# GpSimd's clamp of the distances: one instruction with a minimum and an add, or two instructions

## The diff under test

The clamp computes min(distance, a) + b with two per-partition scalars. Before, one tensor-scalar instruction did both operations. Now one instruction writes the minimum over the distances in place, GpSimd waits for its own semaphore, and a second instruction adds. Nothing else is changed.

```diff
+        s_bound = sem("p_bounded")
...
-                    nc.gpsimd.tensor_scalar(neg[:, h], dist, kn[:, 1:2], kn[:, 7:8], ALU.min, ALU.add).then_inc(s_neg, 1)
+                    nc.gpsimd.tensor_scalar(dist, dist, kn[:, 1:2], None, ALU.min).then_inc(s_bound, 1)
+                    pool.wait_ge(s_bound, at + 1)
+                    nc.gpsimd.tensor_scalar(neg[:, h], dist, kn[:, 7:8], None, ALU.add).then_inc(s_neg, 1)
```

## The computation

```python
def b_splines(x, grid, k):
    x = x[..., None]
    bases = ((x >= grid[:-1]) & (x < grid[1:])).astype(x.dtype)
    for j in range(1, k + 1):
        left = (x - grid[:-(j + 1)]) / (grid[j:-1] - grid[:-(j + 1)])
        right = (grid[j + 1:] - x) / (grid[j + 1:] - grid[1:-j])
        bases = left * bases[..., :-1] + right * bases[..., 1:]
    return bases

def kan_layer(x, grid, w_base, w_spline):
    base = jax.nn.silu(x) @ w_base.T
    bases = b_splines(x, grid, K)
    spline = jnp.einsum('nig,oig->no', bases, w_spline)
    return base + spline
...
h = kan_layer(xf, grid, w1_base, w1_spline)      # 128 -> 512
out = kan_layer(h, grid, w2_base, w2_spline)     # 512 -> 128
```

## Baseline

| | before |
|---|---|
| median of 3 runs | 549.75 us (549.41 to 550.75) |
| the profiled execution | 550.69 us |
| its span | 548.9 us |
| TensorE matmul busy | 420.8 us (77%) |
| VectorE busy | 380.4 us (69%) |
| ScalarE busy | 379.6 us (69%) |
| GpSimd busy | 338.3 us (62%) |
| GpSimd L421, the clamp | 151.0 us in 40 instructions |

### Its profile

One profiled execution on the slowest core, in us unless ns is written; L12 is line 12 of the kernel. 1 busy time (PEld: TensorE's weight loads), 2 busy tenths in 40 slices (PEclk: granted clock), 3 DMA queues, 4 the chain that ended last, 5 costly groups with the idle time before them and its releaser, 6 DMA issues.

```text
span 548.9 us, 4428 instructions
## 1 busy us (share of the span) xinstructions
PE 420.8 (77%) x1036; PEld 194.1 (35%) x1036; DVE 380.4 (69%) x649; ACT 379.6 (69%) x634; POOL 338.3 (62%) x206
## 2 busy tenths in 40 slices
PE   3999976989947864309999999992994399565665
PEld 3234563655813322104444444430441143221221
DVE  4999968533366657777655777777677776777775
ACT  2572365263558868888558787878878888888772
POOL 9000020223287688788837888888797877887960
PEclk9999978997888895858999999999898599878877
DMA  9300000000000000000000000000000000000000
GB/s 321 167 2 0 0 0 2 0 0 1 0 0 2 0 0 1 0 0 1 1 0 1 0 0 21 1 1 0 0 0 1 19 0 0 0 0 1 20 0 20
DMA packets 3206, 7.98 MB, mean 15 GB/s; under 512 B 368, under 2 KB 2672, under 8 KB 2928
## 3 DMA queue, kind: packets, MB, share of 16 engines
q1 hardware_dynamic: 2608, 7.08, 3.3%
q10 hardware_dynamic: 576, 0.66, 0.5%
HBM read 6.69 MB, written 1.05 MB: 14 GB/s over the span
## 4 chain that ended last, share of the span: by engine, by line
PE 42%; ACT 22%; DVE 16%; issue 10%; POOL 8%; DMA 1%; DVEq 1%; ACTq 0%; SPq 0%; POOLq 0%
PE ps L1004 12%; PE ps L1047 12%; POOL arena L421 6%; ACT ps L639 6%; DVE ps L1336 6%; ACT arena L645 5%; ACT arena L646 5%; DVE arena L1343 5%; PE ps L807 4%; PE ps L789 3%; ACT ps L642 2%; PE ps L918 2%; PE ps L818 1%; DMA x<-in_x 1%; ACT arena L619 1%
## 5 line engine op out<-in xcount | busy, mean ns | idle before, releaser
L421 POOL TENSOR_SCALAR arena<-arena,kn 128x1024 f32<-128x1024 f32 x40 | 151.0, 3775 | 73.8 <-ACT arena L619 73.8
L1047 PE MATMUL ps<-arena,w 128*128 128x512 f32 (+1 forms) x288 | 144.6, 657 | 49.9 <-DVE arena L1343 33.9
L1004 PE MATMUL ps<-arena,w 128*128 (+1 forms) x216 | 97.4, 613 | 29.8 <-ACT arena L708 22.6
L1330 DVE SCALAR_TENSOR_TENSOR ps<-arena,kn,ps 128x512 f32<-128x512 f32 x80 | 60.4, 756 | 73.8 <-ACT ps L642 73.8
L1047 PEld LDWEIGHTS ps<-arena,w 128*128 128x128 f32 x288 | 57.6, 207 | 136.6 <-issue 87.0
L427 POOL TENSOR_TENSOR arena<-arena 128x1024 f32<-128x1024 f32 x40 | 94.1, 2352 | 0.0
L1334 DVE SCALAR_TENSOR_TENSOR arena<-ps,kn,arena 128x512 f32<-128x512 f32 x80 | 60.1, 751 | 34.1 <-ACT arena L646 34.1
L639 ACT ACTIVATE ps<-arena,neg_knots 128x512 f32<-128x512 f32 x80 | 55.0, 687 | 28.9 <-DVE arena L1343 28.9
L624 ACT ACTIVATE arena<-arena 128x1024 f32<-128x1024 f32 x40 | 42.3, 1057 | 45.8 <-POOL arena L421 45.8
L1004 PEld LDWEIGHTS ps<-arena,w 128*128 128x128 f32 x216 | 42.4, 197 | 84.6 <-issue 60.9
L1336 DVE SCALAR_TENSOR_TENSOR ps<-ps,kn,arena 128x512 f32<-128x512 f32 x80 | 60.0, 750 | 0.0
(11 more groups left out here) (177 smaller groups left out, 445.7 us busy)
## 6 DMA issues: line engine op xcount, KB each, us to landing
w<-in_w SPq DMA_DIRECT2D x2, 2304.0 KB, 13.5
x<-in_x SPq DMA_DIRECT2D x4, 256.0 KB, 5.8
out<-t SPq DMA_DIRECT2D x4, 256.0 KB, 2.2
arena<-in_wa ACTq DMA_DIRECT2D x1, 288.0 KB, 4.9
arena<-in_wb SPq DMA_DIRECT2D x1, 256.0 KB, 6.6
consts<-in_consts ACTq DMA_DIRECT2D x1, 192.0 KB, 3.9
arena<-in_consts ACTq DMA_DIRECT2D x1, 136.0 KB, 5.9
vecs<-in_vecs ACTq DMA_DIRECT2D x1, 28.0 KB, 5.2
```

The costliest lines, as they stand in the source:

```text
L421: nc.gpsimd.tensor_scalar(neg[:, h], dist, kn[:, 1:2], kn[:, 7:8], ALU.min, ALU.add).then_inc(s_neg, 1)
L1004: ins = nc.tensor.matmul(ps[:, m, :], w1[:, k, m * P:(m + 1) * P], operand(n, k), start=(k == 0), stop=(k == SLOTS - 1))
L1047: ins = nc.tensor.matmul(out_bank(c), w2[:, m, k, :], operand(n0 + m, k), start=(m == 0 and k == 0), stop=(m == MT - 1 and k == SLOTS - 1))
L1330: nc.vector.scalar_tensor_tensor(ps[:, P_BANK, :], neg[:, h, j, :], kn[:, 0:1], ps[:, P_BANK, :], ALU.add, ALU.mult).then_inc(s_inner, 1)
```

## Forecast, written ahead of the run

In the last 400 us the steady halves were taken as bound by the loop between ScalarE and VectorE, not GpSimd. Gains of 3.9, 1.8 and 0.2 us sum to 5.9 us, giving 543.9 us, range 540.5 to 547.5.

## On the chip

The kernel now needs 12.4% more time.

| | before | after |
|---|---|---|
| median of 4 runs | 549.74 us (549.41 to 550.75) | 618.29 us (617.52 to 619.17) |
| ratio, 95% interval | | 1.124 (1.122 to 1.127) |
| span of the profiled execution | 548.9 us | 617.4 us |
| GpSimd busy | 338.3 us | 414.9 us |

What follows compares the result with a forecast made beforehand.

Steps and rivals of the forecast that it cites:

- I estimate each new instruction at 0.95 to 1.5 us: GpSimd's split clamp: each instruction priced between two measured rates, the pair with its wait at 2.5 us, 1.3 us less than before.
- the mix of minimum and add: GpSimd's old clamp instruction: its 3,775 ns for 1,024 columns was laid to combining these operations, not to having two.
- The way to the other side: Clamp pair about 5.1 us if a lone add is slow; each job grows some 2.2 us, near 575 us; slower 0.18.
- The reading of the path: Last 400 us: a faster clamp pays only in a few places, 5.9 us in all; steady halves give almost nothing.
- Three clamps in full: First job and before job 2, where ScalarE idles 2.90 and 4.10 us: 3 x 1.3 = 3.9 us gained.
- Behind the copies of a chunk: Four places after a chunk's copies, where VectorE limits the gain to 0.45 us each: 1.8 us.

## Looking back

### Why the prediction was wrong

**The main cause.** The kernel went from 549.7 to 618.3 us because GpSimd's tensor-scalar instruction with one operation takes 2.84 us for 1,024 columns, so that the split clamp takes 5.77 us where the one instruction took 3.76 us, from its start to the next instruction's, and ScalarE waits for the clamp in every half of a job. Two runs show it. With each of the two given a second operation that changes no value, the pair took 2.40 us and the kernel 546.3 us. With the clamp left as one instruction and 1.88 us of unrelated fills put ahead of it, the kernel took 611.8 us.

**The step that failed: "I estimate each new instruction at 0.95 to 1.5 us".** It was set between the rate of a fill and that of minimum with maximum, as if a single operation could not cost more than a pair. It measured 2.84 and 2.85 us, two to three times as much. Minimum with maximum is no measure for it: that is one of three cheap pairs, 1.19 us for 1,024 columns, while a minimum, an add and a multiplication alone took 2.84 to 2.85 us. (The bounds were a little off too: 6,007 ns for 7,089 columns is 0.87 us for 1,024, not 0.85, and doubling the 762 ns of 512 columns to 1.5 us overstates the 1.19 us measured.) The prediction also said that the mix of minimum and add is what costs. Minimum twice and add twice, which mix nothing, took 3.79 us. Of the nine forms timed, only the three cheap pairs were fast.

**The way to the other side was named, and mis-sized.** The prediction's rival was a lone add at a slow rate, a pair of 5.1 us and 575 us. Both operations were slow, not one. And the sum did not hold even for 5.1 us: 2.2 us more for each of 20 jobs is 44 us, which gives 594 us, and the prediction gives no reason for less.

What a longer clamp costs is read from the kernel before. In a steady job clamp, L624, four squares, SiLU and distances add up to 9.12 us in one half, and the same without the SiLU to 8.59 us in the other: 17.71 us. From clamp to clamp the two halves take 18.22 us, as ScalarE and VectorE need, so 0.51 us a job is slack. It lies in the first of the two halves shown here, which lasts 9.63 us because ScalarE waits for VectorE within it:

```profile
404.39 3.78 POOL L421 TENSOR_SCALAR arena<-arena,kn 128x1024 f32<-128x1024 f32 x1 [1.01 <-ACT arena L619]
...
414.02 3.78 POOL L421 TENSOR_SCALAR arena<-arena,kn 128x1024 f32<-128x1024 f32 x1 [2.04 <-ACT arena L619]
...
422.61 3.77 POOL L421 TENSOR_SCALAR arena<-arena,kn 128x1024 f32<-128x1024 f32 x1 [1.02 <-ACT arena L619]
```

With 2 x 2.01 us more the job should take 17.71 + 4.02 = 21.73 us. The starts of the clamps after, 11.09 and 10.57 us apart, give 21.66 us. Twenty such jobs would give 20 x (21.66 - 18.22) = 68.8 us against 68.5 us measured, but not all jobs are steady, and the match is partly chance. From the first clamp to the thirteenth the time grew from 112.99 to 137.38 us, 24.4 us or 2.03 us for each of the 12 halves: there was no slack in them. From the thirteenth to the fourteenth it did not grow but shrank. These are the timelines of GpSimd there, before and then after:

```profile
265.90 3.77 POOL L421 TENSOR_SCALAR arena<-arena,kn 128x1024 f32<-128x1024 f32 x1 [1.01 <-ACT arena L619]
...
283.36 3.77 POOL L421 TENSOR_SCALAR arena<-arena,kn 128x1024 f32<-128x1024 f32 x1 [9.88 <-ACT arena L619]
```

```profile
290.15 2.84 POOL L422 TENSOR_SCALAR arena<-arena,kn 128x1024 f32<-128x1024 f32 x1 [0.98 <-ACT arena L622]
...
303.68 2.84 POOL L422 TENSOR_SCALAR arena<-arena,kn 128x1024 f32<-128x1024 f32 x1 [3.94 <-ACT arena L622]
```

Before, 17.46 us lie between the two; after, 13.53 us, where 2.0 us more would have made 19.5. TensorE hid these 6 us: it runs three blocks of matmuls without a pause here (246.8 to 342.3 us before), and the other engines waited for it before the change already, VectorE 5.3 us and ScalarE 4.4 us around this place, against 0 and 2.3 us after. From the fourteenth clamp to the last the time grew by 46.2 us, 1.78 us for each of 26 halves. That makes 24.4 - 3.9 + 46.2 = 66.7 us, and the 2.0 us of the last clamp bring it to 68.7 us.

**The reading of the path held in direction; its terms were right only in sum, and part of the gain was taken back at the end.** The prediction said that a faster clamp pays only in a few places, 5.9 us for 1.3 us a clamp. The kernel with the cheap pairs is that case, with 3.76 - 2.40 = 1.36 us a clamp: it gained 3.4 us by the medians (2.4 to 4.7 us by the interval) and 4.8 us by the spans of the profiled executions. In its trace the last L1346 starts at 536.23 us, where the kernel before has L1343 at 542.68 us, so 6.45 us had been gained by then. Of that, 0.89 us was a lead of this execution at its first clamp (start 152.02 instead of 152.91 us), where both kernels had done the same work. The other 5.6 us are near the 5.9 us forecast, but not place by place. Three clamps in full, 3.9 us, had been forecast for the first jobs. The five intervals between the starts of the first six clamps shrank by 3.88 us, but two of them by 1.35 us and three by about 0.4 us, so this match is luck in part. Behind the copies of a chunk four such intervals shrank by 0.39 to 0.41 us each, where 0.45 us had been forecast. The last four matmuls then gave 1.65 us back. These are the timelines of TensorE, before and then with the cheap pairs:

```profile
543.42 1.98 PE L1047 MATMUL ps<-arena,w 128*128 128x512 f32 x4 [1.00 <-DVE arena L1343]
```

```profile
536.97 3.63 PE L1050 MATMUL ps<-arena,w 128*128 128x512 f32 x4 [1.81 <-DVE arena L1346]
```

The stretches of the same two kernels give TensorE's busy time and granted clock, first ahead of these matmuls and then in them:

```profile
539.00:543.40 4.40, 3.42 (x4) 1.03 (x4) 3.20 (x6) 2.32 (x4) 0.00 (x0) 0.65 0.00 0
543.40:545.40 2.00, 1.98 (x4) 0.67 (x4) 0.56 (x1) 0.00 (x0) 0.00 (x0) 1.00 0.00 0
```

```profile
532.40:536.90 4.50, 2.75 (x4) 0.70 (x4) 3.30 (x6) 2.47 (x4) 0.00 (x0) 0.62 0.00 0
536.90:540.60 3.70, 3.63 (x4) 1.17 (x4) 0.61 (x2) 0.00 (x0) 0.00 (x0) 0.54 0.00 0
```

Before, the last four ran at a granted clock of 1.00, which is 2.4 GHz, after TensorE had been busy 3.42 of 4.4 us. With the cheap pairs they ran at a mean of 0.54, nearly all of it at 1.2 GHz, after it had been busy 2.75 of 4.5 us. With minimum and maximum in one instruction and the add left out, the kernel took 542.9 us, and its last four matmuls took 3.65 us.

What stays open is why a few pairs of operations are fast on GpSimd and the other forms slow. The trace shows their lengths and not what the engine does within them.

### What to carry to other kernels

Do not price a GpSimd instruction from another one with a different pair of operations, and do not take half an instruction for half its cost: time the exact form, alone, before it is put on the path. Where a tensor-scalar on GpSimd needs one operation or a dear pair, try a neutral second operation that makes it multiplication with add or minimum with maximum (a maximum with 0.0 changes nothing here because the distances are absolute values); here that took 2.84 us down to 1.2 us. For a slower engine off the bound, add up the loop that runs through it (here 17.71 us against 18.22 us) before taking its idle time for slack.

### What the runs showed of the hardware that was not expected

- One operation costs more than two: a lone multiplication took 2.85 us for 1,024 columns, two multiplications in one instruction 1.19 us. The Trainium skill's page "GPSIMD Engine Reference", section 3.1 (Elementwise — side-by-side cycle accounting), puts loop bodies with k ≤ 2 at 1.03 cycles an element, and 512 elements at 1.8 cycles at 769 ns. The traces agree with 769 ns for minimum with maximum (763 ns for 512 columns), but 1,024 columns took 1,189 ns and not twice as much, so for this pair not all of the 763 ns is in the columns: 0.83 ns each makes 426 ns, and some 337 ns are fixed. At the page's 1.2 GHz, 1.03 cycles are by estimate 0.86 ns, near these 0.83 ns and far from the 3.3 ns a column of minimum with add and the 2.5 ns of the minimum alone.
- GpSimd's and VectorE's instructions hindered each other when both read SBUF. With single GpSimd instructions added beside the convolution, sixteen scalar-tensor-tensor instructions of VectorE with both inputs in SBUF took 13.80 us beside them and 10.95 us without, and GpSimd's minimum with maximum took 2.95 us there and 1.19 us alone. The Trainium skill's page "SBUF — State Buffer", section "Who interferes with whom", says that a VectorE instruction with two SBUF inputs contends with a GpSimd instruction that reads SBUF; by that rule the trace agrees. In the spline jobs, where VectorE takes one input from PSUM, its L1336 and L1339 took 750 ns before and after, although GpSimd was busy 76.6 us longer.
